# A decoder block on one core: another order of TensorE's and VectorE's work in each step, and six unread products ahead of a transpose

**Profile.** How to read it: one execution, slowest core, us unless ns; L and a number is a source line. 1 busy time by engine, 2 the same in 40 slices (tenths; PEclk the granted TensorE clock), 3 DMA queues, 4 the chain that set the end, 5 groups by cost and what they waited for, 6 DMA issues and landing times.

```text
span 776.0 us, 20121 instructions
## 1 busy us (share of the span) xinstructions
PE 647.1 (83%) x7712; PEld 525.7 (68%) x7713; DVE 442.3 (57%) x817; ACT 276.1 (36%) x322; POOL 213.2 (27%) x267
## 2 busy tenths in 40 slices
PE   5678889788888889787518999999999899999994
PEld 4555656555565656554317898888888798889883
DVE  6254767677685867676755454544635455653331
ACT  2334343432524343463005352434325143432220
POOL 5102224141323424143331123132222313222222
PEclk9978989989898989987758999999999999999998
DMA  8200010000101000000443343341514225121110
GB/s 284 69 0 28 2 41 30 32 24 15 39 27 41 27 14 27 14 21 22 145 148 134 83 130 89 104 113 34 177 34 136 77 64 157 20 37 27 27 31 9
DMA packets 32196, 49.18 MB, mean 63 GB/s; under 512 B 4288, under 2 KB 25664, under 8 KB 32160
## 3 DMA queue, kind: packets, MB, share of 16 engines
q1 hardware_dynamic: 20192, 31.87, 12.0%
q0 software_dynamic: 9216, 14.19, 9.0%
q10 hardware_dynamic: 2752, 2.63, 1.0%
HBM read 36.93 MB, written 12.67 MB: 64 GB/s over the span
## 4 chain that ended last, share of the span: by engine, by line
PE 54%; DVE 22%; issue 9%; DMA 4%; POOL 4%; ACT 4%; DVEq 1%; ACTq 1%; POOLq 1%; SPq 0%
PE psum L970 19%; PE psum L981 12%; PE psum L709 7%; DMA out_dram<-x,meta 3%; DVE m L1157 3%; DVE wsplit L1213 3%; PE psum L799 2%; PE psum L700 2%; DVE xn L1124 2%; PE psum L718 2%; DVE st L1110 2%; DVE rden L1164 2%; ACT wsplit L519 2%; PE psum L817 1%; POOL rs L370 1%
## 5 line engine op out<-in xcount | busy, mean ns | idle before, releaser
L970 PE MATMUL psum<-v,wsplit 128*128 128x128 f16 x2496 | 145.1, 220 | 0.4 <-issue 0.3
L970 PEld LDWEIGHTS psum<-v,wsplit 128*128 128x128 f16 x2496 | 142.6, 98 | 1.8 <-issue 0.9
L1332 DVE TENSOR_TENSOR est<-psum,est 128x1024 f32<-128x1024 f32 x39 | 47.7, 1223 | 116.0 <-PE psum L970 115.9
L439 POOL DMA_INDIRECT out_dram<-x,meta x39 | 65.9, 1689 | 126.1 <-DVE x L1373 117.4
L981 PE MATMUL psum<-wsplit,KS 128*128 128x256 f16 x624 | 72.5, 273 | 12.5 <-issue 8.2
L593 ACT ACTIVATE est<-psum 128x1024 f32<-128x1024 f32 x39 | 39.9, 1024 | 109.9 <-PE psum L970 109.9
L981 PEld LDWEIGHTS psum<-wsplit,KS 128*128 128x128 f16 x624 | 58.9, 98 | 24.9 <-issue 18.4
L970 PE MATMUL psum<-xn,wsplit 128*128 128x128 f16 x1248 | 73.5, 221 | 2.4 <-DVE est L1332 1.2
L970 PEld LDWEIGHTS psum<-xn,wsplit 128*128 128x128 f16 x1248 | 71.7, 99 | 4.7 <-issue 4.5
L1213 DVE SCALAR_TENSOR_TENSOR wsplit<-raw_w,wsplit 128x2048 f32 (+1 forms) x24 | 54.2, 2288 | 21.9 <-ACT wsplit L519 14.9
L433 POOL DMA_DIRECT2D xrec<-xs x41 | 23.7, 579 | 149.7 <-issue 146.1
(11 more groups left out here) (211 smaller groups left out, 1027.0 us busy)
## 6 DMA issues: line engine op xcount, KB each, us to landing
raw_w<-in_L_ffn_w_dram SPq DMA_DIRECT2D x24, 1024.0 KB, 5.4
xrec<-xs POOLq DMA_DIRECT2D x42, 130.0 KB, 2.4
cin<-in_ctx_dram SPq DMA_DIRECT2D x8, 256.0 KB, 2.8
xin<-in_x_dram SPq DMA_DIRECT2D x8, 256.0 KB, 3.0
out_dram<-x ACTq DMA_DIRECT2D x8, 256.0 KB, 2.3
out_dram<-x,meta POOLq DMA_INDIRECT x39, 3.8
xs<-padrec ACTq DMA_DIRECT2D x4, 130.0 KB, 2.7
xs<-padrec SPq DMA_DIRECT2D x4, 130.0 KB, 2.9
```

The lines of the kernel that those rows point to most:

```text
L439: pool.indirect_dma_start(out=out_rows, out_offset=bass.IndirectOffsetOnAxis(ap=meta[k % UNROLL][:, 0:1].bitcast(U32), axis=0), in_=yw[k % ...
L970: last = nc.tensor.matmul(r[:, f * P:(f + 1) * P], w, rows_[:, kb, :], start=(kb == 0 and n == 0), stop=(kb == KB - 1 and n == 2))
L1332: V.tensor_tensor(h[:], ring[(2 * k + 1) % TURNS][:, :], su[:], ALU.mult).then_inc(S["h"], 1)
```

**Starting point.**

- time, median of 3 runs: 773.03 us (770.15 to 774.16)
- profiled execution, its own time: 777.55 us
- profiled execution, span: 776.0 us
- mean granted TensorE clock: 0.920
- busy: TensorE: 647.1 us, 83%
- busy: VectorE: 442.3 us, 57%
- busy: ScalarE: 276.1 us, 36%
- busy: GpSimd: 213.2 us, 27%

**Computes.**

```python
# x: (8, 256, 256); ctx: (8, 256, 256)
# 1. retention without softmax
h = layernorm(x); Q, K, V = h @ W_Q, h @ W_K, h @ W_V
A = einsum('btc,bsc->bts', Q, K) * D            # D[t, s] = 0.99 ** (t - s) for t >= s, else 0
x = x + swapaxes(A @ V, -2, -1).reshape(B, T, C)
# 2. cross attention, 16 heads of 16, rotary positions, causal
h = layernorm(x)
Q, K = rope(heads(h @ wq.T)), rope(heads(ctx @ wk.T)); V = heads(ctx @ wv.T)
x = x + merge(softmax(causal(Q @ K.T / 4)) @ V) @ wo_w.T + wo_b
# 3. mixture of 8 experts (256 -> 1024 -> 256), the two best per token
h = layernorm(x); w, i = top_2(softmax(h @ gate_w)); w = w / w.sum(-1)
x = x + sum_e weight_e * ((silu(h @ w1[e]) * (h @ w3[e])) @ w2[e])
```

**Change tried.** On TensorE, the piece `scores(s2, 3)` goes behind the projection `qT`, `scores(s2, 4)` behind `proj`, `v` ahead of `scores(s2, 5)`, `retention_scores` ahead of `maxima_transposed`, and `retention` ahead of `x2nT` and the first `shifted_scores`. Ahead of the transposes `x1nT` six products of 512 columns (bf16) are written to the place that the transposes then overwrite; nobody reads them. The wait for x1n comes behind them. On VectorE, `remainder` of k goes ahead of `maximum(s2, 3)`, the sum x2 and its statistics ahead of `maximum(s2, 4)`, and `attention(s2, 0)` ahead of `records`.

```diff
-            def transposes(step, bt, src):
+            def transposes(step, bt, src, fill=0, wait=None):
                 r = unit(step, bt)
+
+                for _ in range(fill):
+                    nc.tensor.matmul(r, ident_b[:], future[:].unsqueeze(1).broadcast_to([P, BANK // P, P]), start=True, stop=True)
+                if wait is not None:
+                    pe.wait_ge(S[wait], bt.c)
                 for k in range(KB):
...
                 if s2:
                     scores(s2, 2)
-                if s2:
-                    scores(s2, 3)
                 if s1:
                     pe.wait_ge(S["xnT_sb"], s1.c)
...
                     columns("qT", s1, wmat["WQ"], xnT[s1.par])
                 if s2:
-                    scores(s2, 4)
+                    scores(s2, 3)
                 if s3:
                     pe.wait_ge(S["attn0"], s3.c)
                     pe.wait_ge(S["attn1"], s3.c)
                     rows("proj", s3, atT, wmat["woT"])
                 if s2:
+                    scores(s2, 4)
+                if s1:
+                    rows("v", s1, xnT[s1.par], wmat["WV"])
+                if s2:
                     scores(s2, 5)
                 if s1:
-                    rows("v", s1, xnT[s1.par], wmat["WV"])
+                    retention_scores(s1)
                 if s2:
                     maxima_transposed(s2)
                 if s1:
-                    retention_scores(s1)
                     pe.wait_ge(S["k_lo"], s1.c)
                     split_pairs("kst0", s1)
                     split_pairs("kst1", s1)
+                    retention(s1)
                 if s3:
                     pe.wait_ge(S["x2n"], s3.c)
                     transposes("x2nT", s3, x2n)
                 if s2:
                     pe.wait_ge(S["mT_sb"], s2.c)
                     shifted_scores(s2, 0)
-                if s1:
-                    retention(s1)
                 if s2:
                     shifted_scores(s2, 1)
...
                 if s1:
-                    pe.wait_ge(S["x1n"], s1.c)
-                    transposes("x1nT", s1, xn[s1.par])
+                    if s1.first:
+                        pe.wait_ge(S["consts"], 1)
+                    transposes("x1nT", s1, xn[s1.par], 6, "x1n")
...
# VectorE
                     maximum(s2, 2)
+                if s1:
+                    remainder(s1, "k")
+                if s2:
                     maximum(s2, 3)
-                if s1:
-                    remainder(s1, "k")
-                if s2:
-                    maximum(s2, 4)
                 if s3:
                     dve.wait_ge(S["x1_bias"], s3.c)
                     dve.wait_ge(S["proj_ps"], s3.c)
...
                     statistics("ln3", s3, x2, st3, ag3)
                 if s2:
+                    maximum(s2, 4)
                     maximum(s2, 5)
...
                     remainder(s1, "q")
+                if s2:
+                    attention(s2, 0)
                 if s3:
                     records(s3)
                 if s2:
-                    attention(s2, 0)
                     attention(s2, 1)
```

More of the change, by code:

```diff
@@ L892, in body @@
                 if s2:
-                    scores(s2, 5)
+                    scores(s2, 4)
                 if s1:
@@ L896, in body @@
                 if s2:
+                    scores(s2, 5)
+                if s1:
+                    retention_scores(s1)
+                if s2:
                     maxima_transposed(s2)
                 if s1:
-                    retention_scores(s1)
                     pe.wait_ge(S["k_lo"], s1.c)
@@ L1235, in body @@
                     maximum(s2, 2)
-                    maximum(s2, 3)
                 if s1:
@@ L1239, in body @@
                 if s2:
-                    maximum(s2, 4)
+                    maximum(s2, 3)
                 if s3:
```

**After the run.** The kernel now needs 4.3% less time.

The changed kernel takes 738.67 us (median of 4 runs, 737.26 to 740.50), against 771.97 us for the kernel before beside it (4 runs): a ratio of 0.957, 95% interval 0.954 to 0.961, or 33 us less. The profiled execution has a span of 735.7 us and a mean granted clock of 0.944.

What follows compares the result with a forecast made beforehand. TensorE was taken as the busiest engine of the attention steps (238 of 280 us), stopped by two waits and slowed by a half clock. Six full steps give 30 us, the first and last 1 more: 773 - 31 = 742 us, range 731 to 758.

Steps and rivals of the forecast that it cites:

- The clock: TensorE behind the 2.2 us wait for x1n: 7.19 us granted 0.53 cost 3.4 us; this should mostly go.
- The wait for the maximum: TensorE's wait for a maximum, 1.8 us a time, should be filled with work by the projection qT.
- Retention earlier: Ahead of x2nT and shifted scores: VectorE waited 2.93 us for retention, so x1, its statistics and x1n come earlier.
- The sum: Per step 1.8 + 2.2 + 3.4 = 7.4 us, less 1.3, about 6; 5 taken; six steps 30 us, ends 1 more.
- The 16.0 us of waits that it put on x1n: TensorE's waits for the rows x1n in the attention steps, 60 to 340 us: 16.0 us, 2.2 us a time.
- The 1.3 us by which the products might outlast the wait: Six products ahead of x1nT, about 0.22 us each at full clock, take 1.3 us, deducted from the step's 7.4 us.
- The step from 6 to 5 us: VectorE has 30 us of work a step and must wait for retention, the deviation and q, so 5 us was taken.

Runs made afterwards that it cites:

- first half's moves alone: Kernel before, with scores behind qT, proj and v, retention_scores ahead of maxima_transposed, VectorE's remainder of k and sum x2 moved; no products: 756.59 us, ratio 0.976.

**Why the prediction was right, and what it left out.**

The forecast was 742 us (731 to 758) for a measured 738.67 us. The runs that took the change apart, with their ratios to the kernel before:

| kernel | time, us | ratio (95%) | profiled execution, us | six steps, us | clock, 60 to 300 us |
|---|---|---|---|---|---|
| before | 771.97 | 1 | 777.55 | 252.6 | 0.89 |
| the change | 738.67 | 0.957 (0.954 to 0.961) | 737.28 | 222.6 | 0.98 |
| new order, no products | 757.96 | 0.978 (0.970 to 0.985) | 765.62 | 237.9 | 0.89 |
| old order with the products | 759.66 | 0.981 (0.976 to 0.986) | 759.07 | 240.8 | 0.98 |
| retention moved alone | 758.96 | 0.980 (0.976 to 0.984) | 759.77 | 240.6 | 0.92 |
| first half's moves alone | 756.59 | 0.976 (0.970 to 0.982) | 755.39 | 238.0 | 0.92 |
| retention moved, products | 755.87 | 0.976 (0.969 to 0.983) | 759.62 | 233.1 | 0.96 |
| the change, products behind the wait | 761.97 | 0.986 (0.979 to 0.993) | 755.55 | 235.4 | 0.94 |
| the change, retention put back | 745.77 | 0.964 (0.958 to 0.970) | 739.96 | 224.9 | 1.00 |
| the change, attention put back | 731.98 | 0.949 (0.941 to 0.956) | 729.79 | 216.7 | 1.00 |

The time is the median of a kernel's executions; the six steps (from the context's transposes of the second sequence to those of the eighth) and the clock are of its one profiled execution, which can be 8 us away from the median, so a difference of a few microseconds between two of these lengths is weak evidence.

**The main cause.** The gain of 33 us has two parts of about the same size, and they add up. The six unread products in TensorE's wait for the rows x1n keep its clock, in most steps, from going to half behind that wait: with the old order they alone took 14 us off (759.66 against 773.57 us beside it), and on top of the new order 19 us (757.96 to 738.67). The new order of the pieces takes away or shortens waits of TensorE, and with some of them the low clock behind them: alone it took 16 us off, and on top of the products 21 us (759.66 to 738.67). In ratios, 1.9% and 2.2% alone and 4.3% together. Within the order the moves in the step's first half are worth 17 us alone and 24 us on top of retention moved and products (755.87 to 731.98, both with the attention at its old place).

**The clock: right in kind, too large in size.** The prediction took 7.19 us at a granted clock of 0.53 behind the wait for x1n as every step's, put 3.4 us a step on it and expected most of that back. Behind the five waits of 2.2 us between 60 and 300 us the granted clock was 0.63, 0.53, 0.53, 0.54 and 0.65, which is about 3 us a step. The products alone took 2.0 us off a step (252.6 to 240.8 us in six), 2.6 us on top of the new order (237.9 to 222.6). From 60 to 300 us the clock went from 0.89 to 0.98 either way. Why the time follows the clock only in part is not settled by the runs, beyond that steps of the old order took 40.2 and 40.4 us at the full clock with TensorE busy for 34.7 us.

What keeps the clock up is work in the wait, not a somewhat shorter wait: with retention moved alone the wait for x1n fell from 2.2 to 1.1 us, and the 7.19 us behind it were still granted 0.55. With the same products behind the wait the kernel took 761.97 us, 23 us more than with them ahead of it. The Trainium skill, page "TensorE: Matmul & The Clock Gate", section "What's actually happening", says that the gate passes all or half of the clock pulses by how busy the array has been recently. By that rule work that nobody reads counts as well as any other, and the trace agrees: the old order with the products had a clock of 0.98 against 0.89 without.

**The wait for the maximum: right, and too small.** The prediction said that the projection qT would stand where TensorE waited 1.8 us. This wait fell from 10.8 to 0.2 us from 60 to 340 us. But the prediction put all of the lost clock behind the wait for x1n, and the clock fell behind this wait too: 0.79 and 0.76 in the windows behind two of the six. The first half's moves alone took 2.4 us off a step (252.6 to 238.0 us in six) and brought the clock from 0.89 to 0.92. With retention moved and the products in place, but the old first half, TensorE waited for a maximum (1.8 us, then 0.8 us ahead of the transposed maxima), VectorE then waited 1.9 us for retention's scores, and in a step looked at the clock fell behind the first of these waits (0.81). Its first step with three sequences in work had the full clock and took 37.2 us, the same step with the new first half 35.2 us; the later ones took 40.1 to 41.6 us at the lower clock, with the new first half and the full clock 36.5 to 36.8 us.

**Retention earlier: right in direction.** VectorE's wait for retention went from 2.9 to 1.6 us in a step. Put back, with all the rest of the change kept, the kernel took 745.77 us, 7 us more, though the intervals of the two ratios overlap a little.

**The sum: right in total, in part by luck.** It counted 7.4 us a step to be had, less 1.3 us for products that outlast the wait, about 6 us, and took 5 us for six steps, 30 us. The six steps gave 30.0 us, in a profiled execution of the kernel before that was 5.6 us longer than its median. Its terms were off both ways: the clock behind x1n gave 2.0 to 2.6 us and not 3.4, the first half's moves, with the clock behind them, 2.4 and not 1.8. The 16.0 us of waits that it put on x1n include 0.8 us ahead of another pair of rows. A step of before was given as 43.9 us, one of the longer ones; the mean of six is 42.1 us. Retention had five pieces of work behind it ahead of x1nT, not four. The 1.3 us by which the products might outlast the wait was 0.2 us in a step at the full clock (x1n ready at 180.83 us, its transposes at 181.01) and 1.3 us in one where they ran at half (217.92 and 219.19 us). The step from 6 to 5 us was put on waits in VectorE's work on retention, the deviation and q. What the runs show in its place is the third move on VectorE, of which the prediction said nothing: without it the six steps come to 216.7 us, 6.0 us less a step than before.

**What it left out: the attention ahead of the records seems to cost time.** With this one move undone the kernel took 731.98 us, ratio 0.949 against 0.957 (the intervals just overlap), and its six steps were 5.9 us shorter. In the change the rows xn at the start of a step wait up to 2.3 us for GpSimd, which first issues four scatters that the records release; with the attention put back this wait is 0.4 us in the step looked at. The Trainium skill, page "PSUM — Partial Sum Buffer", section "Engine vs sequencer instructions", says that GpSimd's queue is strictly first in, first out. The trace agrees: the statistics were ready at 196.24 us and taken up at 198.46 us, behind the last scatter. Part of the difference is clock (0.98 and 1.00): behind one of these waits, at 123.54 us, it fell to 0.76. The whole new order without products (757.96 us, with this move) was no better than the first half's moves alone (756.59 us, without it), and its trace has these waits as well, up to 1.9 us; how much of that they account for was not measured.

**The gain outside of the six steps** is about 3 us by the medians. The two profiled executions differ by more (776.0 and 735.7 us of span, 40.3 us): 30.0 us in the six steps, 3.5 us ahead of them, 2.2 us between them and the experts, and 4.7 us in the experts' loop, which is the same code (368.7 and 364.0 us). That last part is no effect that the change was shown to have.

**What to carry to other kernels.**

Where the granted clock drops right behind a wait, the wait costs what it lasts and again what the work behind it loses. Unread products ahead of the semaphore can give back much of the second part: here six of them, 1.3 us, did so in a wait of 2.2 us and in one of 1.1 us; other numbers were not tried. Look behind every wait for it, not only behind the longest. Then look at a step at the full clock: if it is still much longer than TensorE's work, it is waits between engines that hold it, and another order can free it. When an order is changed in several places, undo each one alone, and follow the in-order lists of the engines that seem idle: here one move seems to have taken back about 7 us of some 40 that the rest gave.

**What the runs showed of the hardware that was not expected.**

The length of a wait alone doesn't tell whether the clock falls behind it. In the new order without products a wait of 1.20 us for x1n had 0.54 granted in the 7.19 us behind it. In the changed kernel a longer wait, 1.58 us ahead of the transposes of xn, left it at full speed, and one of 1.75 us at the same place two steps earlier did not (0.76):

```profile
200.34:207.53 7.19, 7.15 (x43) 4.97 (x44) 7.12 (x10) 2.25 (x3) 0.00 (x0) 1.00 0.00 0
```

Even the same wait at the same place came out both ways. TensorE waited 1.71 us for xn at 295.06 us in the new order without products, and 1.71 us at 201.28 us in the change with retention put back. The windows behind the two:

```profile
295.06:302.25 7.19, 7.18 (x34) 4.89 (x36) 6.52 (x8) 2.25 (x3) 0.00 (x0) 0.76 0.00 0
```

```profile
201.28:208.47 7.19, 7.14 (x43) 4.98 (x44) 7.12 (x10) 2.25 (x3) 0.00 (x0) 1.00 0.00 0
```

And the clock fell where TensorE had hardly waited. In the changed kernel it was at half while the products of one step ran, with a single wait of 0.5 us in the 7.19 us ahead of them, in which TensorE was busy for 6.67 us at 1.00:

```profile
216.79:219.19 2.40, 2.40 (x11) 0.93 (x7) 2.37 (x5) 1.02 (x1) 2.12 (x3) 0.54 0.20 70
```

What made the difference in these pairs was not tried.
